# Moving the context path ahead of x, interleaving V·Wo with the queries, and widening the attention matmul in a one-core Flamingo block

**Profiler page.** How to read it: one execution, slowest core, us unless ns; L and a number is a source line. 1 busy time by engine, 2 the same in 40 slices (tenths; PEclk the granted TensorE clock), 3 DMA queues, 4 the chain that set the end, 5 groups by cost and what they waited for, 6 DMA issues and landing times.

```text
span 356.2 us, 5269 instructions
## 1 busy us (share of the span) xinstructions
PE 326.3 (92%) x2016; PEld 291.1 (82%) x2016; DVE 230.4 (65%) x512; ACT 163.9 (46%) x330; POOL 104.2 (29%) x99
## 2 busy tenths in 40 slices
PE   0499928999999999999899999999999999999995
PEld 0248826888899999999798889999999997887795
DVE  2847961645676887887798886566676564631760
ACT  3456752542545444544664743434347325630411
POOL 8230004000432445443325554322432522000121
PEclk9999996999999999999999999999999999999998
DMA  5990000005000000000000000000000015000011
GB/s 162 391 326 2 2 1 0 2 0 203 35 0 2 0 1 2 3 0 0 3 0 3 0 2 0 2 0 2 0 2 1 3 36 172 0 0 2 0 61 63
DMA packets 9652, 13.18 MB, mean 37 GB/s; under 512 B 955, under 2 KB 8537, under 8 KB 9561
## 3 DMA queue, kind: packets, MB, share of 16 engines
q1 hardware_dynamic: 9265, 12.81, 10.8%
q10 hardware_dynamic: 296, 0.01, 0.0%
q0 software_dynamic: 64, 0.01, 0.0%
HBM read 10.72 MB, written 2.10 MB: 36 GB/s over the span
## 4 chain that ended last, share of the span: by engine, by line
PE 75%; DVE 14%; ACT 5%; issue 2%; DMA 2%; POOL 2%; SPq 0%; POOLq 0%; DVEq 0%; ACTq 0%
PE ps L1348 20%; PE ps L1349 19%; PE ps L1350 19%; PE ps L1538 4%; PE ps L1488 4%; PE ps L1421 3%; DMA resid<-in_x_dram 2%; PE ps L1695 2%; DVE small L1021 1%; PE ps L1466 1%; DVE Wml L1161 1%; PE ps L1435 1%; DVE small L993 1%; DVE E L1049 1%; DVE small L1070 1%
## 5 line engine op out<-in xcount | busy, mean ns | idle before, releaser
L567 POOL TENSOR_TENSOR E<-E,small 128x1248 f32<-128x1248 f32 x16 | 36.4, 2275 | 54.5 <-DVE small L1058 54.5
L1348 PE MATMUL ps<-VWh,ph 128*128 128x256 f32 x160 | 46.7, 292 | 2.3 <-DVE pl L1096 2.1
L1350 PE MATMUL ps<-VWh,pl 128*128 128x256 f32 x160 | 45.2, 283 | 0.0
L1349 PE MATMUL ps<-VWl,ph 128*128 128x256 f32 x160 | 45.2, 283 | 0.0
L772 ACT ACTIVATE ph<-ps 128x512 fp32r<-128x512 f32 (+1 forms) x48 | 23.5, 524 | 46.8 <-PE ps L1538 46.8
L1348 PEld LDWEIGHTS ps<-VWh,ph 128*128 128x128 f32 x160 | 30.5, 190 | 4.8 <-issue 4.0
L1096 DVE TENSOR_TENSOR pl<-ps,ph 128x512 fp32r<-128x512 f32 (+1 forms) x48 | 27.1, 592 | 10.9 <-ACT ph L772 10.9
L1348 PE MATMUL ps<-Ah,xnh 128*128 128x390 f32 (+1 forms) x96 | 33.9, 354 | 0.0
L1349 PE MATMUL ps<-Al,xnh 128*128 128x390 f32 (+1 forms) x96 | 33.8, 352 | 0.0
L1350 PE MATMUL ps<-Ah,xnl 128*128 128x390 f32 (+1 forms) x96 | 33.8, 352 | 0.0
L1348 PE MATMUL ps<-Wqh,xnh 128*128 128x512 f32 x64 | 27.6, 431 | 6.5 <-DVE xf L1016 6.4
(11 more groups left out here) (192 smaller groups left out, 820.8 us busy)
## 6 DMA issues: line engine op xcount, KB each, us to landing
resid<-in_x_dram SPq DMA_DIRECT2D x4, 512.0 KB, 7.9
Wkv_s<-in_L_xattn_Wkv_dram SPq DMA_DIRECT2D x2, 1024.0 KB, 9.5
out_dram<-yo SPq DMA_DIRECT2D x3, 512.0 KB, 4.3
wq_raw<-in_L_xattn_Wq_dram SPq DMA_DIRECT2D x1, 1024.0 KB, 9.5
wqT<-in_L_xattn_WqT_dram SPq DMA_DIRECT2D x1, 1024.0 KB, 14.4
Wo_s<-in_L_xattn_Wo_dram SPq DMA_DIRECT2D x1, 1024.0 KB, 15.8
wp_raw<-in_L_ffn_Wp_dram SPq DMA_DIRECT2D x1, 1024.0 KB, 5.8
wm_raw<-in_L_ffn_Wm_dram SPq DMA_DIRECT2D x1, 1024.0 KB, 7.9
```

The source lines that it names most:

```text
L567: pool.tensor_tensor(E[:, t % 2, 0:PACK].rearrange("p (h j) -> p h j", h=HEADS), E[:, t % 2, 0:PACK].rearrange("p (h j) -> p h j", h=HEADS ...
L1348: pe.matmul(dst, lh, rh, start=first, stop=False)
L1349: pe.matmul(dst, lh, rl, start=False, stop=False)
L1350: return pe.matmul(dst, ll, rh, start=False, stop=last)
```

**Starting point.**

- median of 3 runs: 357.89 us
- the profiled execution's own time: 358.0 us
- its span in the profile: 356.2 us
- PE (TensorE) busy: 326.3 us, 92%
- DVE (VectorE) busy: 230.4 us, 65%
- ACT (ScalarE) busy: 163.9 us, 46%
- POOL (GpSimd) busy: 104.2 us, 29%

**Reference program.**

```python
def xattn(x, context):
    xn, cn = layer_norm(x, ln_in), layer_norm(context, ln_ctx)
    q, (k, v) = xn @ Wq, split(cn @ Wkv)
    k, v = concat(k, null_k), concat(v, null_v)
    q, k = l2_normalize(q) * q_scale, l2_normalize(k) * k_scale
    attn = softmax(q @ k.T * 8.0)
    return layer_norm((attn @ v) @ Wo, ln_out)

x = x + tanh(g_xattn) * xattn(plain_layernorm(x), ctx)
x = x + tanh(g_ffn) * ffn(plain_layernorm(x), Wm, Wp, Wc1, Wc2)   # relu(x Wm.T) Wp.T, with a test on
                                                                 # whether a second routed step is needed
```

**Modification.**

- SyncE issues the context's load, then the half of Wkv that makes the keys, and only then x. The scales' rows go to ScalarE's queue.
- The context's norm is computed apart from x's and first. Its inverse root is exp(-0.5·ln(v)) on ScalarE with one Newton step on VectorE; its normalisation and the copy of its transpose move from VectorE to ScalarE. Tanh of the gates comes after them, and brings a second table load.
- TensorE's list: keys(0) ahead of turn_x(0); V·Wo's ten jobs are spread among the jobs of Wq·K and queries 4 and 5, and use two banks instead of four. x tiles 2 and 3 are transposed into other banks.
- P·VW: VWh and VWl lie side by side, and two matmuls of 256 columns with the same weights become one of 512. Its halves are added by a new operation on VectorE for each tile.
- The low part of Wm moves from VectorE to GpSimd, in eight pieces and over other buffers, in tiles 6 and 7 rather than 7 and 8.
- One tile of the feed-forward output is projected earlier, halves of projections stand around the counts, and SyncE reads the flag before it waits for the stores.

```diff
             sp.dma_start(cx[:, :, :], ctx_in.rearrange("b j d -> j b d")).then_inc(ctx_dma, 16)
+            wkv_v = Wkv.rearrange("(k p) n -> p k n", p=P)
+            sp.dma_start(Wkv_s[:, :, 0:INNER], wkv_v[:, :, 0:INNER]).then_inc(wk_in, 16)
             x_load(0)
...
+            def wm_low(h):
+                pool.wait_ge(wm_hi, h + 1)
+                pool.wait_ge(pe_scores, 3 * (6 + 2 * h))
+                for w in quarters(ITER):
+                    pool.tensor_tensor(Wml[:, h, w], wm_raw[:, h, w], Wmh[:, h, w].bitcast(F32),
+                                       ALU.subtract).then_inc(wm_lo, 1)
...
-            act.wait_ge(gate_in, 16 * 2)
-            act.activation(tg, gates, ACT.Tanh).then_inc(tanh_done, 1)
...
+            def context_norm():
+                act.wait_ge(cv_ready, 1)
+                act.activation(vr_x[0:J, 1, 0:B], vr_x[0:J, 0, 0:B], ACT.Ln).then_inc(act_chain, 1)
+                chain[0] += 1
+                act.wait_ge(act_chain, chain[0])
+                act.activation(rs_all[0:J, 0:B], vr_x[0:J, 1, 0:B], ACT.Exp, scale=-0.5).then_inc(cr_guess, 1)
...
+            context_norm()
+            context()
+            context_turned()
+            tanh_of_gates()
             first_z(0)
...
+            def add_halves(s):
+                dve.wait_ge(o_copied, s + 1)
+                dve.tensor_tensor(ob[:, s % 2, :], ps[:, BV, 0:D], ob[:, s % 2, :], ALU.add).then_inc(o_added, 1)
...
+            context_norm()
+            parameters()
+            first_stats(0, CT)
             first_norm()
-            context()
-            parameters()
-            context_turned()
             xn_whole(0)
...
                 for m in range(*PG[g]):
-                    mm = three(ps[:, BV, 0:D], ph[:, m, :], pl[:, m, :], VWh[b][:, m, :], VWl[b][:, m, :],
-                               m == 0, m == KT - 1)
+                    pe.matmul(ps[:, BV, :], ph[:, m, :], VW[b][:, m, :, :].rearrange("p a c -> p (a c)"),
+                              start=m == 0, stop=False)
+                    mm = pe.matmul(ps[:, BV, 0:D], pl[:, m, :], VWh[b][:, m, :], start=False, stop=m == KT - 1)
...
             context_turn()
+            keys(0)
             turn_x(0)
-            keys(0)
+            keys(1)
             turn_x(1)
-            keys(1)
             values()
...
             queries(3)
-            for n in range(3, 6):
+            wq_times_keys(3)
+            values_times_wo(0)
+            for n in range(4, 7):
                 wq_times_keys(n)
+            values_times_wo(1)
             turn_x(2)
             turn_x(3)
+            wq_times_keys(7)
+            wq_times_keys(8)
+            values_times_wo(2)
+            for n in range(9, 12):
+                wq_times_keys(n)
+            for n in range(3, 6):
+                values_times_wo(n)
             queries(4)
-            for n in range(6, 12):
-                wq_times_keys(n)
+            values_times_wo(6)
+            values_times_wo(7)
             queries(5)
-            for n in range(len(VWJ)):
-                values_times_wo(n)
+            values_times_wo(8)
+            values_times_wo(9)
             queries(6)
```

More of the change, by code:

```diff
@@ L141, in flamingo_block @@
         VWB = KT * D * 4
-        VWh = [place(f"VWh{b}", [P, KT, D], F32R, o_vw + 2 * VWB * b) for b in range(B)]
-        VWl = [place(f"VWl{b}", [P, KT, D], F32R, o_vw + 2 * VWB * b + VWB) for b in range(B)]
+        VW = [place(f"VW{b}", [P, KT, 2, D], F32R, o_vw + 2 * VWB * b) for b in range(B)]
+        VWh, VWl = ([VW[b][:, :, a, :] for b in range(B)] for a in range(2))
         top[0] += 2 * VWB * B
@@ L186, in flamingo_block @@
         hh_a = place("hh_a", [P, FT, CW], F32R, o_vw)
-        hl_a = place("hl_a", [P, FT, CW], F32R, o_xn)
+        hl_a = place("hl_a", [P, FT, CW], F32R, o_a)
         hh_b = place("hh_b", [P, FT, CW], F32R, o_a + 2 * AB)
         hl_b = place("hl_b", [P, FT, CW], F32R, o_vw + 2 * VWB)
-        assert HW <= 2 * AB and HW <= QC * XN and HW + DK * CW * 4 <= 2 * VWB
+        assert HW <= 2 * AB and HW + DK * CW * 4 <= 2 * VWB
         hh = [hh_a, hh_a, hh_b, hh_a]
@@ L309, in flamingo_block @@
         wq_hi, wq_lo = sem("wq_hi"), sem("wq_lo")
+        nbc_ready = sem("nbc_ready")
+        cv_ready, cr_guess = sem("cv_ready"), sem("cr_guess")
         nbx_ready, z_ready, z_more, pe_xT, xn_full, xn_hi, xn_lo = map(
@@ L355, in flamingo_block @@
         VWJ = [(b, m) for b in range(B) for m in range(0, KT, 2)]
-        VW_BANK = [(2, 3, 7, 5)[n % 4] for n in range(len(VWJ))]
-        QP = [(0, 1), (2, 3), (2, 3), (0, 1), (2, 3)] + [(0, 1)] * (TILES - 5)
+        VW_BANK = [(2, 3)[n % 2] for n in range(len(VWJ))]
+        QP = [(0, 1), (2, 3), (2, 3)] + [(0, 1)] * (TILES - 3)
         KTB = ((6, 4), (0, 1))
         KBK = ((5, 6), (2, 3))
-        XB = (4, 7, 2, 3, 6, 1, 1, 1)
+        XB = (4, 7, 0, 1, 6, 1, 1, 1)
         TURN = {1: 5, 3: 6, 5: 7}
@@ L524, in _ @@
                 sp.dma_start(ot[c][:, k0:k1, :], yo[:, c % 2, k0:k1, :]).then_inc(done, 16)
-            sp.wait_ge(y_last, 16)
-            for c in range(CH):
-                sp.wait_ge(y_out[c], 16)
             sp.wait_ge(flag_ready, 1)
@@ L543, in _ @@
                 sp.nop()
+            sp.wait_ge(y_last, 16)
+            for c in range(CH):
+                sp.wait_ge(y_out[c], 16)
         @block.gpsimd
@@ L555, in _ @@
             pool.memset(KB[:, :, :, :], 0.0).then_inc(zeroed, 1)
-            pool.memset(VB[:, :, :, :], 0.0).then_inc(zeroed, 1)
+            pool.wait_ge(nbx_ready, 1)
+            for i in range(0, PAIRS, 2):
+                pool.memset(VB[:, i:i + 2, :, :], 0.0).then_inc(zeroed, 1)
             def xn_low(c):
@@ L580, in add_attention, with quarters @@
                                    ALU.add).then_inc(x1_ready, 1)
+            def quarters(n):
+                return [slice(n // 4 * i, n // 4 * i + n // 4) for i in range(4)]
+            def wm_low(h):
[4 more added lines that the diff above has]
+                                       ALU.subtract).then_inc(wm_lo, 1)
             def wp_low(h):
                 pool.wait_ge(wp_hi, h + 1)
-                pool.tensor_tensor(Wpl[:, 4 * h:4 * h + 4, :], wp_raw[:, 4 * h:4 * h + 4, :],
-                                   Wph[:, 4 * h:4 * h + 4, :].bitcast(F32), ALU.subtract).then_inc(wp_lo, 1)
+                for j in range(4 * h, 4 * h + 4):
+                    pool.tensor_tensor(Wpl[:, j, :], wp_raw[:, j, :], Wph[:, j, :].bitcast(F32),
+                                       ALU.subtract).then_inc(wp_lo, 1)
             xn_low(0)
@@ L608, in _ @@
                 normalise(t)
+                if t in (6, 7):
+                    wm_low(t - 6)
                 if t in (9, 10):
@@ L634, in _, with tanh_of_gates, first_z @@
                 act.dma_start(rows[a:a + 1, :], src.rearrange("(o n) -> o n", o=1)).then_inc(gb_in, 16)
-            act.wait_ge(gate_in, 16 * 2)
-            act.activation(tg, gates, ACT.Tanh).then_inc(tanh_done, 1)
+            for s in range(2):
+                half = slice(HD * s, HD * s + HD)
+                act.dma_start(rows[4:5, half], q_scale.rearrange("(o n) -> o n", o=1)).then_inc(par_in, 16)
+                act.dma_start(rows[5:6, half], k_scale.rearrange("(o n) -> o n", o=1)).then_inc(par_in, 16)
             act.preload_act_table_set("natural_log_exp_and_others")
             chain = [0]
-            def first_z(g):
+            def tanh_of_gates():
+                act.wait_ge(gate_in, 16 * 2)
+                act.activation(tg, gates, ACT.Tanh).then_inc(tanh_done, 1)
+                act.preload_act_table_set("natural_log_exp_and_others")
+            def context_norm():
[4 more added lines that the diff above has]
+                act.activation(rs_all[0:J, 0:B], vr_x[0:J, 1, 0:B], ACT.Exp, scale=-0.5).then_inc(cr_guess, 1)
+            def first_z(g, k0=0, k1=CT):
                 act.wait_ge(nbx_ready, g + 1)
@@ L645, in first_z, with context, context_turned @@
                     act.wait_ge(pe_xT, 2)
-                for t in range(CT * g, CT * g + CT):
+                for t in range(CT * g + k0, CT * g + k1):
                     act.activation(z[:, t % CT, :], resid[:, t, :], ACT.Identity, scale=rs_x[:, t:t + 1],
                                    bias=nb_x[:, t:t + 1]).then_inc(z_first, 1)
+            def context():
+                act.wait_ge(nbc_ready, 1)
+                for b in range(B):
+                    act.activation(cz[:, b, :], cx[:, b, :], ACT.Identity, scale=rs_all[0:J, b:b + 1],
+                                   bias=nb_all[0:J, b:b + 1]).then_inc(cz_ready, 1)
+            def context_turned():
+                act.wait_ge(qk_ready, 1)
+                act.wait_ge(pe_czT, 1)
+                for k in range(DK):
+                    act.activation(cT[:, k, :], ps[:, 5, B * J * k:B * J * k + B * J], ACT.Identity,
+                                   scale=cx_gb[:, 0, k:k + 1], bias=cx_gb[:, 1, k:k + 1]).then_inc(cT_ready, 1)
```

(124 more changed lines are left out.)

46 lines of the change are left out of this document (15 added, 31 removed).

**Outcome.** The kernel now needs 4.0% less time.

The changed kernel takes 343.66 us (median of four runs, 343.42 to 343.87), against 357.97 us of four runs of the kernel before: a ratio of 0.960 with a 95% interval of 0.9583 to 0.9616. The profiled execution took 343.77 us, and its span is 342.0 us.

What follows compares the result with a forecast made beforehand. TensorE was taken as the bound, busy 326.3 of 356.2 us. Gains of 4.5, 7, 2.4, 2, 1.6 and about 1 made 18.5 us; less 0.5, 357.9 - 18.0 = 339.9, rounded to 340 us, range 334 to 347.

Steps and rivals of the forecast that it cites:

- filling these waits: TensorE's 8.1 us of waits at 44 to 55 us, filled by V·Wo jobs; 7 us counted as gain.
- the clock: Queries 4 after those waits: twelve matmuls at the higher clock, 0.20 us less each, gain 2.4 us.
- the start: Before the queries: keys' weights ahead of x, keys(0) near 9.5 us, x about 2 us later; gain 4.5 us.
- P·VW: In 160 groups on TensorE: three matmul starts become two, about 0.01 us less each; gain 1.6 us.
- took off 0.5 us: Deduction for 16 VectorE additions of about 0.4 us and V·Wo on two banks, mostly hidden.
- The prediction's way to 360 us: Added VectorE work and GpSimd's subtractions make VectorE the loop's bound, late x delays work; about 360 us, slower chance 0.03.
- Wm's low part: In the loop, TensorE's 2.1 us wait for pl behind this VectorE work; moving it to GpSimd gains 2 us.
- The end: The kernel's tail: claimed to give about 1 us.
- The large term: V·Wo jobs filling the waits at 44 to 55 us, 7 us, and queries 4 at the higher clock, 2.4 us.

**Why the prediction was right in the sum and wrong in its terms.**

The time that was forecast, 340 us, lay 3.7 us below the measured 343.66, and the range of 334 to 347 us held it. The forecast gain was 18.0 us and the measured one is 14.3. The terms did not come out alike, and the range was 13 us wide, so that the hit says little about them.

**The main cause of the gain is the order around V·Wo.** TensorE used to wait 1.7 us for A's low part and 6.4 us for xf, and then to work through queries 4 (the fifth group) at the lower clock, while ten V·Wo jobs of 1.3 to 1.7 us that needed neither stood behind them in its list. The prediction gave 9.4 us to filling these waits and to the clock. With that order alone put back (on ScalarE and VectorE too, with its PSUM banks) the changed kernel took 353.94 us, 10.3 us more, and 9.4 us more by its trace; the waits came back as 5.5 and 2.1 us. In the changed kernel the waiting time is filled, as TensorE's timeline shows:

```profile
44.00 1.46 PE L1545 MATMUL ps<-Wo_s,VB 128*128 128x256 f32 x6
47.41 1.89 PE L1545 MATMUL ps<-Wo_s,VB 128*128 128x256 f32 x8
51.34 1.46 PE L1545 MATMUL ps<-Wo_s,VB 128*128 128x256 f32 x6
54.76 3.19 PE L1545 MATMUL ps<-Wo_s,VB 128*128 128x256 f32 x14
```

The clock's part shows in the stretch from 56 to 60 us (length, TensorE's busy time and count, granted clock, DMA share, GB/s). In the kernel before it was granted half, the 1.2 GHz level, after about 6 us of idle time:

```profile
56.00:60.00 4.00, 4.00 (x10) 0.50 0.00 0
```

In the changed kernel TensorE was not idle before it, and the full 2.4 GHz were granted:

```profile
56.00:60.00 4.00, 3.39 (x16) 1.00 0.00 0
```

The Trainium skill ("TensorE: Matmul & The Clock Gate", What's actually happening) names these two levels and ties the lower one to an idle engine; both stretches agree.

**The term that failed is the start: forecast 4.5 us, worth about 1.** The prediction counted on the keys starting near 9.5 us instead of 15.6, less about 2 us for x, which now lands behind their weights. With the start alone put back the kernel took 344.69 us, 1.0 us more, though keys(0), the first half of the keys' matmuls, then began 3.2 us later. The prediction erred twice in it.

First, it put keys(0) at 9.5 us, and they began at 12.49. It reckoned with the keys' weights and with x, and not with TensorE's first job, which turns the parameters' rows. The change moved the scales' rows to ScalarE's queue behind six others. The last was issued at 5.12 us. The DMA engines were filling up with the bulk loads (share 0.53 from 5.1 to 6.0 us, 1.03 from 6.3 us on), and TensorE had the row at 10.4 us. The context's transposes stand behind that job in TensorE's list, though the normalised context was ready at 9.1 us. X's statistics stand behind the parameters on VectorE, and were held up too. They began as soon as the parameters were done, so it was never x's landing that they waited for. With the null value's rows ahead of the bulk loads, and the scales' and norms' rows first on ScalarE's queue, TensorE had all rows at 9.07 us, and the kernel took 342.28 us: 1.4 us less, and 1.4 to 1.5 less at each point of the trace behind. The Trainium skill ("DMA: Bandwidth & Descriptors", Issuing engines are not separate DMA queues) says that loads started by different engines run on the same 16 DMA engines and interleave; the row on ScalarE's queue that took 5.3 us beside SyncE's bulk agrees.

Second, it took the gain at keys(0) for a gain behind them. Of 3.1 us only 1.5 were left at queries(0) and 0.5 at queries(2). The first 1.6 lie in TensorE's list: keys(0) took 6.59 us and not 5.66, the first transposes of x (turn_x(0)), which used to fill the wait for the turned context, now cost 0.4 behind it, and 0.2 are a wait for xf. But a faster keys(0) would have won little. In the run with the old order around V·Wo, whose start is that of the changed kernel, keys(0) took 5.72 us, and most of what that won was lost in a longer wait for xf, which stands behind Wq's low part on VectorE:

```profile
24.67 2.89 PE L1477 MATMUL ps<-cT,Wkv_s 128*128 128x154 f32 x20 [0.55 <-DVE xf L1064]
```

Its keys ended 0.84 us earlier than the changed kernel's, and its queries(0) began only 0.26 us earlier, at 27.30 us. So x's chain, whose transposes now come behind keys(0), held the queries nearly where they were. The next 1.0 went on ScalarE. In the kernel before its timeline read

```profile
22.88 0.61 ACT L708 ACTIVATE xnh<-xf 128x512 fp32r<-128x512 f32 x1
23.44 0.59 ACT L657 ACTIVATE kn<-ps 77x512 f32<-77x512 f32 x1
25.78 1.06 ACT L663 ACTIVATE ksq<-kn 78x1024 f32<-78x1024 f32 x1
```

and in the changed kernel it reads

```profile
20.66 0.63 ACT L749 ACTIVATE xnh<-xf 128x512 fp32r<-128x512 f32 x1 [2.01 <-DVE xf L1076]
24.91 0.63 ACT L749 ACTIVATE xnh<-xf 128x512 fp32r<-128x512 f32 x1 [0.62 <-DVE xf L1076]
25.45 1.06 ACT L698 ACTIVATE kn<-ps 77x512 f32<-77x512 f32 x2
26.54 1.06 ACT L704 ACTIVATE ksq<-kn 78x1024 f32<-78x1024 f32 x1
```

The keys' matmuls end earlier (22.8 us, not 25), but ScalarE's list has xnh ahead of their copies, and xnh (xf's high part) now waits for xf, made from x's transposes, which stand behind the keys. So the squares of the keys come 0.8 us later than before, the scaling of the keys on VectorE follows them (30.36 instead of 29.59 us), the sums of query 0's squares follow that, and queries(2) wait 1.1 us for the bank that query 1's squares free. In the kernel before, queries(2) waited for nothing. That ScalarE's order costs this 1 us is read from the traces and not shown: no run changed it.

**P·VW: forecast 1.6 us, worth nothing.** The prediction held VectorE's additions mostly hidden, and took off 0.5 us for them and for the two banks. Three starts of 0.12 us did become one of 0.24 and one of 0.12, and over the tiles in which TensorE sets the pace that gives 0.8 us. In the tiles in which VectorE sets it, its addition of 0.42 us per tile takes as much back. With three matmuls and without the addition the kernel took 343.75 us against 343.66. The prediction's way to 360 us, VectorE as the bound of the loop, came true only in this small part.

**Wm's low part: forecast 2 us, worth about 1.2.** The wait of 1.8 us for the low probabilities became one of 0.95 and two below 0.3. With the subtraction back on VectorE the kernel took 345.09 us, and its trace fell behind by 1.2 us. Some of the rest was given back beside GpSimd: while its pieces run, four of VectorE's small operations take four times as long. The changed kernel's timeline of VectorE in the eighth tile:

```profile
159.40 0.70 DVE L1140 TENSOR_SCALAR small<-small 128x2 f32<-128x2 f32 x1
160.82 0.66 DVE L1149 SCALAR_TENSOR_TENSOR small<-small 128x2 f32<-128x2 f32 x1
161.52 0.66 DVE L1150 SCALAR_TENSOR_TENSOR small<-small 128x2 f32<-128x2 f32 x1
162.21 0.67 DVE L1151 SCALAR_TENSOR_TENSOR small<-small 128x2 f32<-128x2 f32 x1
```

and GpSimd's beside it:

```profile
160.03 2.83 POOL L591 TENSOR_TENSOR Wml<-wm_raw,Wmh 128x256 fp32r<-128x256 f32 x4
```

Such operations on two numbers per partition take 0.16 us elsewhere. Here the last three end 0.70 us apart, the length of one of GpSimd's four pieces, as if VectorE got in once per piece. The Trainium skill ("VectorE: DVE Perf Modes", Two Vector instructions with no wait between them) says that VectorE's second read interface to SBUF is shared with GpSimd; the rows agree with such sharing. TensorE pays for it with 12.0 us from the seventh tile's transposes to the eighth's, where the kernel with the subtraction on VectorE took 10.8 us. The pieces are still the better choice: by the tenth tile's transposes that kernel is 1.5 us behind, 0.3 of them from the start.

**The end: forecast 1 us, read as 1.3** from the last tile's transposes to the end of the span. No run tested the reordered projections and counts alone, so their share of it is not shown.

So the sum missed the gain by 3.7 us: one term was a little low (9.4 us where the trace has 10.5) and three were too high (by 3.5, 1.6 and 0.8 us). The large term was right for the reason that was given; that the others did not carry the sum out of its range was luck.

**What to carry to other kernels.**

Before an engine's idle stretch is shortened at its cause, look in the same engine's list for jobs behind it that need nothing from it: moving them ahead filled 8 us here and kept the clock up, and it was worth ten times the whole rebuilding of the start. When work is pulled forward, check which of its inputs lands last, the few bytes of a parameter row among them, and issue small rows before everything that is not needed sooner (worth 1.4 us here). Then follow the in-order lists of the engines that drain the work, since a list that still has the old order can hold the gain back, as ScalarE's seems to have done here.

**What the runs showed of the hardware.**

The kernel's first large matmuls run at half the rate while the profile's granted clock reads 1.00. In the changed kernel's timeline of TensorE's weight loads, those of keys(0) are 0.85 us apart and those of keys(1), the same shape, 0.43 us:

```profile
15.98 0.25 PEld L1482 LDWEIGHTS ps<-Wkv_s,cT 128*77 128x77 f32 x1 [0.60 <-issue]
16.83 0.25 PEld L1482 LDWEIGHTS ps<-Wkv_s,cT 128*77 128x77 f32 x1 [0.60 <-issue]
20.21 0.15 PEld L1482 LDWEIGHTS ps<-Wkv_s,cT 128*77 128x77 f32 x1 [0.28 <-issue]
20.64 0.15 PEld L1482 LDWEIGHTS ps<-Wkv_s,cT 128*77 128x77 f32 x1 [0.28 <-issue]
```

The stretch of the slow ones (length, TensorE's busy time and count, granted clock, DMA share, GB/s):

```profile
12.00:16.00 4.00, 3.51 (x5) 1.00 1.03 389
```

The DMA engines were as busy beside the fast ones (share 1.11 from 20 to 24 us), so their load is not what sets the two apart. Half the rate is what the lower clock would give; that it was the clock is inferred. For the first work after the start, read the rate from the distance of starts and not from the granted-clock row.

How many are slow changes from one trace to the next. Seven of keys(0)'s eight were slow in the changed kernel, which began them at 12.49 us, and five in the kernel before, at 15.59. But with the old order around V·Wo and the same start as the changed kernel, begun at 12.52 us, it was five too. So it is not shown that earlier work runs slower for longer.
